# Degrees of a row pair inverted together one slot ahead, masked rows summed on TensorE, two residual buffers, sums and layer norms placed by a table

### Which function is being tuned?

```python
h = relu(layernorm(x))
K = 0.5 * (adj + adj.T) * sigmoid(U @ U.T)          # 2048 x 2048
deg = max(K.sum(-1), 1e-12); d = rsqrt(deg)
x = x + w_scale * ((K * d[:, None] * d[None, :]) @ h)
h = relu(layernorm(x)) @ W
lh = leaky_relu(h, 0.2)
e = (lh @ a_src)[:, None] + (lh @ a_dst)[None, :]
dj = 0.8 * adj + 0.2 * e
att = softmax(where(dj > 0, dj, -1e12), axis=1)      # over the first node axis
x = x + relu(att @ h)
```

### Which lines change?

- Degrees are summed, clamped and raised to -0.5 for two rows at once (three in slot 1, one in slot 8), at the end of the slot that made the rows; scaling and multiplication of these rows follow in the next slot. All K rows and their transposes are made in slots 1 to 7. `left_row` waits for the multiplication of the row whose buffer it takes.
- The masked rows are summed on TensorE: 32 matmuls of a `hidden` tile with the flag column, two columns wide, into `acc0`; ScalarE divides by 2048 and adds the result as the bias of the copy of `acc1`. GpSimd's `lone` and TensorE's four matmuls with a uniform column are gone.
- `x1` has two buffers, and `move_x1` is gone.
- Scaling of mean and variance moves from VectorE to ScalarE. The layer norm of graph b+2 moves from the end of the step into slots 13 to 15; what follows layer 0 (J_AGG and the rest) comes one slot earlier.
- The sums of row 5 on are made in slots 1 to 7, those of the graph after next in slots 8 to 15 and at the end.

```diff
-ROWS_AT = {1: [1, 2], 2: [3, 4], 3: [5, 6], 4: [7, 8], 5: [9, 10], 6: [11, 12], 7: [13, 14],
-           8: [15, 16], 9: [17]}
-K_IN = {r: [r] if r >= REUSE else [r + 1] if r + 1 < REUSE else [] for r in range(TILES)}
...
-J_AGG, J_X1, J_CENTER, J_NORM, J_TURN, J_NEXT = 10, 11, 12, 13, 14, 14
+ROWS_AT = {1: [1, 2, 3]} | {j: [2 * j, 2 * j + 1] for j in range(2, 8)}
+K_IN = {j: [2 * j, 2 * j + 1] for j in range(1, 8)}
+ENDED_AT = {1: [0, 1, 2]} | {j: [2 * j - 1, 2 * j] for j in range(2, 8)} | {8: [TILES - 1]}
+ENDED = [ENDED_AT[j] for j in sorted(ENDED_AT)]
...
+SUMS_AT = {1: units_from((5, 0), (5, 2)), 2: units_from((6, 0), (6, 2)), 3: units_from((7, 0), (7, 2)),
+           4: units_from((8, 0), (9, 1)), 5: units_from((10, 0), (11, 1)), 6: units_from((12, 0), (13, 0)),
+           7: units_from((14, 0), (15, 0))}
+SUMS_AHEAD_AT = {8: units_from((0, 0), (0, 2)), 9: units_from((0, 3), (1, 1)), 10: units_from((1, 2), (1, 2)),
+                 11: units_from((1, 3), (2, 0)), 12: units_from((2, 1), (2, 1)), 13: units_from((2, 2), (3, 0)),
+                 14: units_from((3, 1), (3, 2)), 15: units_from((3, 3), (3, 3))}
+SUMS_AHEAD_END = units_from((4, 0), (4, 2))
...
+J_AGG, J_X1, J_CENTER, J_NORM, J_TURN, J_LEAKY = 9, 10, 11, 12, 13, 14
+J_MEAN0, J_CENTER0, J_NORM0 = 13, 14, 15
...
@@ GpSimd @@
-            def invert_degree(b, r):
-                pool.wait_ge(s_degc, TILES * b + r + 1)
-                nc.gpsimd.tensor_tensor(deg_inv[:, r:r + 1], deg[:, r:r + 1], minus_half[:, r:r + 1],
-                                        ALU.pow).then_inc(s_deg, 1)
+            def invert_degrees(b, rows):
+                r, z = rows[0], rows[-1] + 1
+                pool.wait_ge(s_degc, len(ENDED) * b + ENDED.index(rows) + 1)
+                nc.gpsimd.tensor_tensor(deg_inv[:, r:z], deg[:, r:z], minus_half[:, r:z],
+                                        ALU.pow).then_inc(s_deg, z - r)
...
-            def lone(b):
...
-            def move_x1(b):
...
@@ VectorE @@
-            def degree(b, r):
...
+            def degrees(b, rows):
+                r, z = rows[0], rows[-1] + 1
+                dve.wait_ge(s_drained, work_base(b) + TURN_AT[z])
+                dve.wait_ge(s_k, TILES * b + z)
+                if r == 0 and b > 0:
+                    dve.wait_ge(s_dw, b)
+                nc.vector.tensor_reduce(deg[:, r:z], deg_part[:, 5 * r:5 * z].rearrange("p (r n) -> p r n", n=5),
+                                        AX_X, ALU.add).then_inc(s_degp, 1)
+                dve.wait_ge(s_degp, len(ENDED) * b + ENDED.index(rows) + 1)
+                nc.vector.tensor_scalar(deg[:, r:z], deg[:, r:z], 1e-12, None, ALU.max).then_inc(s_degc, 1)
...
@@ ScalarE @@
+                if r > LEFTS:
+                    act.wait_ge(s_mm0, TILES * b + r - LEFTS + 1)
...
+            def mean_scale(n):
+                act.wait_ge(s_lsum, n + 1)
+                nc.scalar.activation(ln_mean[:, :], ln_mean[:, :], ACT.Copy, scale=1.0 / CH).then_inc(s_mean, 1)
...
+            def lone_out(b):
+                act.wait_ge(s_lone, b + 1)
+                nc.scalar.activation(lone_mean[:, 0:1], acc0[:, 0:1], ACT.Copy, scale=1.0 / NODES).then_inc(s_lmean, 1)
+
             def acc1_out(b):
-                act.wait_ge(s_acc1, b + 1)
-                nc.scalar.activation(left[:, LEAKY_T:LEAKY_T + ROW], acc1[:, :], ACT.Copy).then_inc(s_hpt, 1)
+                act.wait_ge(s_mm1, TILES * (b + 1))
+                act.wait_ge(s_lmean, b + 1)
+                nc.scalar.activation(left[:, LEAKY_T:LEAKY_T + ROW], acc1[:, :], ACT.Identity,
+                                     bias=lone_mean[:, 0:1]).then_inc(s_hpt, 1)
...
@@ TensorE @@
-            def gather_lone(b):
-                pe.wait_ge(s_lsm, b + 1)
-                for q in range(CHUNKS):
-                    m = pe.matmul(chunk_of(acc1, q), lone_sum[:, :], uniform[:, 0:1].to_broadcast([P, CHUNK]),
-                                  start=False, stop=True)
-                m.then_inc(s_acc1, 1)
+            def gather_lone(b, l0):
+                pe.wait_ge(s_flag, b + 1)
+                pe.wait_ge(s_agg, b + 2 if l0 else b + 1)
+                for half in range(2):
+                    for j in range(TILES):
+                        m = pe.matmul(acc0[half * CH:(half + 1) * CH, 0:2], hidden[:, j * CH:(j + 1) * CH],
+                                      flag[:, j:j + 2], start=(j == 0), stop=(j == TILES - 1))
+                m.then_inc(s_lone, 1)
...
@@ TensorE, step @@
-                    gather = (lambda: gather_row(b, j - 2)) if j >= 2 else None
                     if rows:
-                        row(b + 1, rows[0], gather)
-                    elif gather is not None:
-                        gather()
+                        turn_row(b + 1, rows[0], FIRST)
+                    if l0:
+                        for r in ENDED_AT.get(j - 1, []):
+                            multiply_row(b + 1, r)
+                    if j >= 2:
+                        gather_row(b, j - 2)
+                    if rows:
+                        turn_row(b + 1, rows[0], REST)
                     for r in rows[1:]:
-                        row(b + 1, r)
+                        turn_row(b + 1, r, slice(None))
...
                 gather_row(b, TILES - 2)
+                gather_lone(b, l0)
                 gather_row(b, TILES - 1)
-                gather_lone(b)
```

More of the change, by code:

```diff
@@ L118, in gnn_program @@
         x_norm = sb("x_norm", ROW)
-        x1 = sb("x1", ROW)
+        x1 = [sb(f"x1_{i}", ROW) for i in range(2)]
         hidden = sb("hidden", ROW)
@@ L137, in gnn_program @@
         summed = sb("summed", CHUNKS)
-        lone_sum = sb("lone_sum", CH)
-        uniform = sb("uniform", 1)
-        one = sb("one", 1)
+        lone_mean = sb("lone_mean", 1)
         u_sb = src_row[0:RANK, :]
@@ L387, in step @@
                     if l0:
[L388 to L392, removed]
+                        for n in SUMS_AT.get(j, []):
+                            sum_unit(b + 1, n)
                         if j == J_X1:
@@ L401, in step @@
                             sum_unit(b + 2, n)
+                    if l0 and j in ENDED_AT:
+                        invert_degrees(b + 1, ENDED_AT[j])
+                    if more and j == J_NORM0:
+                        normalize(2 * (b + 2))
                 if more:
[L403 to L410, removed]
+                    for n in SUMS_AHEAD_END:
+                        sum_unit(b + 2, n)
                 add_layer1(b, work_base(b + 1) + (W_STEP if l0 else 2))
             nc.gpsimd.memset(minus_half[:, :], -0.5).then_inc(s_const, 1)
-            nc.gpsimd.memset(one[:, :], 1.0).then_inc(s_const, 1)
-            pool.wait_ge(s_const, 3)
+            nc.gpsimd.memset(ln_eps[:, :], 1e-5).then_inc(s_const, 1)
+            pool.wait_ge(s_const, 4)
             center(0, x_in[:, :])
@@ L419, in _ @@
             sum_row(0, 1)
[L420 to L424, removed]
+            for j in range(1, 9):
+                for r in K_IN.get(j, []):
+                    sum_row(0, r)
+                invert_degrees(0, ENDED_AT[j])
             pool.wait_ge(s_cst, 16)
@@ L520, in flags @@
                 dve.wait_ge(s_t, TILES * (b + 1))
-                nc.vector.tensor_tensor(flag[:, :], low[:, :], dst[:, :], ALU.is_ge).then_inc(s_flag, 1)
+                if b > 0:
+                    dve.wait_ge(s_lone, b)
+                nc.vector.tensor_tensor(flag[:, 0:TILES], low[:, :], dst[:, :], ALU.is_ge).then_inc(s_flag, 1)
             def step(b, l0, more):
                 for j in range(1, TILES):
-                    rows = ROWS_AT.get(j, []) if l0 else []
-                    ended = [r - 2 for r in rows]
+                    made = K_IN.get(j, []) if l0 else []
                     if j >= 2:
                         invert(b, j - 2)
-                    if rows and ended[0] >= 0:
-                        degree(b + 1, ended[0])
                     logits(b, j)
-                    if rows[1:] and ended[1] >= 0:
-                        degree(b + 1, ended[1])
+                    if l0 and j == TILES // 2:
+                        degrees(b + 1, ENDED_AT[j])
                     if l0 and j == J_CENTER:
                         dve.wait_ge(s_x1, b + 2)
-                        mean(2 * (b + 1) + 1, x1_next)
+                        mean(2 * (b + 1) + 1, x1[(b + 1) % 2][:, :])
+                    if more and j == J_NORM0:
+                        variance(2 * (b + 2))
                     if j >= 2:
                         masked(b, j - 1, (0, 1))
-                    if l0 and j == TILES - 1:
+                    if l0 and j == J_LEAKY:
                         leaky(b + 1)
@@ L547, in step @@
                     masked(b, j - 1, (2, 3))
-                    for r in rows[1:]:
-                        make_k(b + 1, K_IN.get(r, []))
-                    if more and j == J_NEXT:
+                    make_k(b + 1, made[1:])
+                    if more and j == J_MEAN0:
```

(46 more changed lines are left out.)

154 lines of the change are left out of this document (53 added, 101 removed).

### Where does the old version spend its time?

One profiled execution on the slowest core, in us unless ns is written; L12 is line 12 of the kernel. 1 busy time (PEld: TensorE's weight loads), 2 busy tenths in 40 slices (PEclk: granted clock), 3 DMA queues, 4 the chain that ended last, 5 costly groups with the idle time before them and its releaser, 6 DMA issues. The chain is left out here.

```text
span 1263.8 us, 13829 instructions
## 1 busy us (share of the span) xinstructions
PE 880.7 (70%) x3888; PEld 369.4 (29%) x3888; DVE 1011.5 (80%) x2258; ACT 663.7 (53%) x1546; POOL 897.8 (71%) x582
## 2 busy tenths in 40 slices
PE   8793589465885679655894669846796658947555
PEld 3351234132331224222341324312342213413111
DVE  3422788996989978997889969898789969896994
ACT  5352357543674447553674437743475526755453
POOL 6958986789768887769867897588877698533002
PEclk9796789787996989876996869968898779978767
DMA  6857567865676658665678656775587656443550
GB/s 225 278 171 295 183 221 267 297 238 186 240 290 243 232 203 284 250 240 207 241 254 307 234 200 232 293 250 199 208 280 261 232 207 243 153 152 133 216 184 33
DMA packets 67069, 286.39 MB, mean 227 GB/s; under 512 B 7456, under 2 KB 11680, under 8 KB 50592
## 3 DMA queue, kind: packets, MB, share of 16 engines
q1 hardware_dynamic: 66992, 285.51, 63.5%
HBM read 281.28 MB, written 4.19 MB: 226 GB/s over the span
## 5 line engine op out<-in xcount | busy, mean ns | idle before, releaser
L314 POOL TENSOR_TENSOR k_rows<-pair 128x512 f32<-128x512 f32 (+1 forms) x320 | 463.5, 1471 | 17.9 <-PE work L816 17.9
L697 ACT ACTIVATE exps<-adjt,low 128x512 f32<-128x512 f32 x512 | 332.5, 685 | 153.8 <-DVE adjt L497 153.8
L497 DVE SCALAR_TENSOR_TENSOR adjt<-adjt,dst,exps 128x512 f32<-128x512 f32 x512 | 361.5, 743 | 61.3 <-ACT exps L697 60.1
L912 PE MATMUL acc<-adjt,weighed 128*64 128x512 f32 x1024 | 305.9, 730 | 101.5 <-ACT weighed L708 101.5
L487 DVE CUSTOM_DVE_ANT_0 adjt<-adjt,src_row 128x2048 f32<-128x2048 f32 x128 | 336.8, 2632 | 13.8 <-ACT src_row L677 6.3
L323 POOL TENSOR_TENSOR deg_inv<-deg,minus_half 128x1 f32<-128x1 f32 x128 | 166.1, 1299 | 110.6 <-DVE deg L463 110.6
L452 DVE CUSTOM_DVE_ANT_0 k_rows<-k_rows,gate 128x2048 f32<-128x2048 f32 (+15 forms) x128 | 187.9, 1468 | 43.8 <-POOL k_rows L314 43.8
L837 PE MATMUL acc<-k_rows,scaled 128*64 128x512 f32 (+3 forms) x640 | 188.5, 598 | 46.8 <-ACT scaled L623 46.8
L837 PE MATMUL acc<-left,scaled 128*64 128x512 f32 (+3 forms) x576 | 160.0, 542 | 35.5 <-ACT scaled L623 35.3
L613 ACT ACTIVATE left<-work 128x512 f32<-128x512 f32 (+3 forms) x288 | 147.8, 517 | 35.7 <-PE work L816 35.6
L816 PE MATMUL work<-cst,k_rows 128*128 128x128 f32 x960 | 146.7, 287 | 18.9 <-ACT left L613 9.8
(11 more groups left out here) (63 smaller groups left out, 793.8 us busy)
## 6 DMA issues: line engine op xcount, KB each, us to landing
adjt<-adj_t SPq DMA_DIRECT2D x128, 1024.0 KB, 5.9
pair<-adj_pairs SPq DMA_DIRECT2D x224, 512.0 KB, 4.7
pair<-adj_pairs SPq DMA_DIRECT2D x32, 384.0 KB, 4.7
pair<-adj_pairs SPq DMA_DIRECT2D x32, 256.0 KB, 2.7
x_in<-x_rows SPq DMA_DIRECT2D x8, 512.0 KB, 6.8
pair<-adj_pairs SPq DMA_DIRECT2D x32, 128.0 KB, 2.7
out_rows<-left SPq DMA_DIRECT2D x8, 512.0 KB, 2.7
cst<-consts SPq DMA_DIRECT2D x1, 130.5 KB, 6.8
```

Source lines behind the costliest of these rows:

```text
L314: nc.gpsimd.tensor_tensor(k_rows[:, at:at + w], p[:, 0:w], p[:, w:2 * w], ALU.add).then_inc(s_sum, 1)
L497: nc.vector.scalar_tensor_tensor(a, a, dst[:, j:j + 1], exps[:, (q % 2) * CHUNK:(q % 2 + 1) * CHUNK], ALU.is_lt, ALU.mult, part_sum[:, 4 * ...
L697: nc.scalar.activation(exps[:, (q % 2) * CHUNK:(q % 2 + 1) * CHUNK], adjt[j % ADJT_SLOTS][:, q * CHUNK:(q + 1) * CHUNK], ACT.Exp, bias=low ...
L912: m = pe.matmul(chunk_of(acc1, q), weighed[j % 2][:, :], adjt[j % ADJT_SLOTS][:, q * CHUNK:(q + 1) * CHUNK], start=(j == 0), stop=False)
```

### How long did it take before?

| Measure | Value |
|---|---|
| median of 3 runs | 1263.58 us (1260.65 to 1266.25) |
| the profiled execution: own time | 1265.59 us |
| the profiled execution: span | 1263.8 us |
| VectorE (DVE) busy | 1011.5 us, 80% |
| GpSimd (POOL) busy | 897.8 us, 71% |
| TensorE (PE) busy | 880.7 us, 70% |
| ScalarE (ACT) busy | 663.7 us, 53% |
| mean granted TensorE clock | 0.84 of full |
| DMA | 286.39 MB, mean 227 GB/s |

### What happened to the run time?

Slower: a run takes 8.5% more time than it did.

The kernel became slower: 1371.97 us against 1263.4 us before on the same chips, a ratio of 1.0851 (95% interval 1.0826 to 1.0877). The forecast was 1187 us.

What follows compares the result with a forecast made beforehand. The prediction took VectorE to set the pace in the steps. About 85 us off the eight steps and some 8 us lost in the prologue gave 1263.6 - 85 + 8 = 1187 us, expected between 1155 and 1230.

Steps and rivals of the forecast that it cites:

- its sum for a step: Steps: 11 to 12 us off each of six full steps, 8 off the seventh and 9 off the last.
- some waiting for exponentials: Steps, above all slot 2: VectorE still waits for exponentials, as ScalarE stands behind two multiplications; no size given.
- the engine that sets the pace: Steps: VectorE is busy 127.19 of 148 us, against 117.66 on GpSimd and 106.00 on TensorE.
- the step's end: Passage between steps: taking 12 us off GpSimd ends the step 6 us or so earlier, removing most of VectorE's 4.55 us stop.
- the estimate was 4 to 8: Step's end: 32 narrow matmuls before the last gather take 4 to 8 us on TensorE.
- The 9 us for the last graph: End of the run: 9 us come off the last step, where the folding stands bare.
- the 8.8 us: Steps: VectorE's 8.8 us wait for ScalarE's copies of transposed blocks before a degree mostly goes.
- 4 to 5 us of busy time off VectorE a step: Steps: half the small degree instructions and the scalings of mean and variance leave VectorE, 4 to 5 us a step.
- The rival named in the prediction: Slots 1 to 7: ScalarE's wait delays exponentials over 1.5 us a slot, ending near 1275 us; chance of slower 0.06.
- The prologue: Prologue: loses some 8 us, as TensorE multiplies before transposing the next pair and the degree, power, scaling chain lies bare.

### Why was the prediction wrong?

The prediction was 1187 us, 6% faster, with 90% on faster. The kernel became 8.5% slower, 1371.97 us. The main cause is that the change puts work that others wait for behind work that they do not need, in three in-order lists, and VectorE waits for it. Its waits are 30.4 us in a step of 157 us, where they were 19 in a step of 148, and its busy time fell by only 1.8 us. The step of the prediction that failed is its sum for a step: it had gains only, 11 to 12 us, and put what the new orders in the lists of TensorE, ScalarE and GpSimd cost at nothing, apart from some waiting for exponentials to which it gave no number. The steps lost 11.3 us each instead. The three places, with what each gave back when it was undone:

- **TensorE's order in a slot, about 50 us.** Both multiplications of ended rows stand before the gather and before the second half of the next row's transposes. They wait for scaled tiles; the gather and the transposes do not. So the work runs in a closed ring: a slot's copies need its transposes, its degrees the copies, its powers and scaled tiles the degrees, the next slot's multiplications the scaled tiles, and the next transposes stand behind the multiplications. With it slots 5 to 9 grow from 39.5 to 47.9 us, and adjacency tiles are asked for late. With five buffers for transposed rows and the gather and transposes first, the kernel took 1323.7 us, 47 us less than with the buffers alone and 48 less than the change, with slots 5 to 9 at 42.5 us. (The kernels with five buffers use the gate of tile row 0 for tile rows 1 and 2 of K, for room; their instructions are the same.) The prediction took VectorE as the engine that sets the pace from the average of a step. In slots 5 to 9 of the kernel before TensorE was the busiest, 37.5 us of 39.8 against VectorE's 34.1, so that there was hardly room in its list for a wait; after, it was busy for 39.8 us of 48.1.
- **The scaling of mean and variance on ScalarE, 30 us.** It was meant to relieve VectorE of instructions of some 0.2 us each. But every scaled value is awaited by GpSimd, and ScalarE comes to it later in its list. In the prologue it stands behind the gates of two rows, and the first layer norm starts at 16.3 us and not at 8.6. With the inversion in slot 1 moved already, putting the scaling back took the kernel from 1347.24 to 1317.54 us. VectorE's busy time fell by it, from 999.9 to 986.5 us, instead of growing: its logits and gate products, and GpSimd's work, took less time each where the layer norm fell in another place. That they overlap less is the likely reason; no run shows it by itself.
- **GpSimd's order in slot 1, 25 us.** Three sums of a row that is needed a slot later stand before the power of the first three degrees. The power ends 7.8 us after the degrees are ready, and VectorE stops for 7.9 us in slot 2. With the power first the kernel took 1347.24 us.

All three undone together (with the five buffers and the gate as said) gave 1261.41 us, which is the time before; so together they are as large as the whole difference between the two kernels. They are not all that the schedule costs, since another part of the change gains 28 us, as the next point shows.

**Masked rows on TensorE and two residual buffers.** The prediction gave the step's end 6 us or so. In the steps the mechanism was right and the size near: alone on the kernel before they gave 1235.51 us, 28 us less, and 4.9 us a step. The narrow matmuls took about 3.5 us a step against 12 us on GpSimd; the estimate was 4 to 8, from no row. The 9 us for the last graph, "where the folding stands bare at the end", failed: with these parts alone it took 5.4 us longer, 120.8 us for 115.4. Bare, GpSimd's masking and folding took only 5.0 us, and 61 of the narrow matmuls took 6.21 us at a granted clock of 0.50. In the changed kernel the steps' gain is spent at once, since the next step's first multiplication waits for GpSimd's power.

**"Degrees are asked for at the end of a slot, when the copies have long landed, so most of the 8.8 us should go."** This step failed. It took the copies' times from the kernel before, where TensorE's order was different. The copies are filled by TensorE, and its list had been rearranged by the same change. Measured, 5.1 us of this wait stayed, 6.5 us were added to the wait for exponentials, and 9.9 us of waits came for things that VectorE had hardly waited for. The forecast took 4 to 5 us of busy time off VectorE a step and measured 1.8. Half of the degree instructions did go, but the products with the gate grew from 187.9 to 211.9 us over the run, and GpSimd's 320 sums from 463.5 to 544.7 us; both engines' instructions are long where they meet.

**The rival named in the prediction** was ScalarE's wait for the multiplication of a row three back, with a time of 1275 us. That wait exists, 89.2 us over the run, but it binds nothing: with five buffers it is gone and the kernel took 1371.1 us against 1371.97. VectorE then waits for degrees instead of exponentials. It was priced as a cost that adds to the slots, when it was one of two waits that end within the same ring. The right direction got 6% because only one cost was looked for, and in the wrong list; even there the time was put at 1275 us.

**The prologue** was forecast to lose 8 us and lost 21.4 in the two profiles compared. Of these 7.6 are the scaling on ScalarE, which the prediction did not see. The remainder is mostly the chain through degree, power, scaling and multiplying that lies bare once a pair, as forecast. Its size is known to some 7 us only: the same prologue reached the first logits at 149.4 us in one profile and at 155.8 and 156.0 in two others, which leaves 7 to 14 us against the 8 of the forecast.

**What stays open.** With all three undone, the kernel is 26 us slower than the one with the step's end alone changed (1261.41 against 1235.51 us). In the two profiles 7.8 are in the prologue and 19 in the steps (142.7 against 140.0 us each), and the last graph is 3.6 us shorter. The stretches point to slots 5 to 9 (42.9 against 39.6 us), where all transposes now fall in slots 1 to 7, and to slots 10 to 15 (49.4 against 46.6 us), where more of the layer norms now lies; slots 0 to 4 are 3.9 us shorter. No run undid these placements.

TensorE's lower clock (0.79 for 0.84 over the run) was not varied by itself. With the same 4336 matmul instructions it was busy for 917.5 us, and for 891.5 with the step's end alone changed, so at the lower clock its work took longer. In slots 5 to 9, where most of a step's loss lies, this can be little of the 8.2 us: TensorE's busy time there grew by 2.3 us, at a granted clock of 0.93 and not 1.00. After the long stop at the step's start the clock is low, but it was there before too: 0.50 in the 20 us around the old stop. The waits came with the change, and the clock fell with the waits; how much it adds is open.

### What carries over to other kernels?

When work is batched or moved to a later slot, write down for each in-order engine what stands directly ahead of every item that another engine waits for, and ask whether that can itself be late. Put what is awaited and has its inputs first; put what waits for a fresh result last. A semaphore wait that is long in the profile is not yet a cost: remove it alone, and see whether the wait moves to the next item of the same ring. A few tenths of a microsecond taken off the busiest engine can be lost many times over if the engine that takes them gets to them later. And ask which engine is tight slot by slot: the busiest one over a step need not be the busiest where the change acts.

### What was not expected of the hardware?

The power of one degree per partition took mostly either 0.55 us or about 2.6 us on GpSimd. Every one of over 2 us overlapped a logits instruction of VectorE or a long product with the gate. In the timeline of the kernel before:

```profile
615.92 2.29 DVE L487 CUSTOM_DVE_ANT_0 adjt<-adjt,src_row 128x2048 f32<-128x2048 f32 x1
615.99 2.63 POOL L323 TENSOR_TENSOR deg_inv<-deg,minus_half 128x1 f32<-128x1 f32 x1 [5.32 <-DVE deg L463]
...
620.66 0.75 DVE L497 SCALAR_TENSOR_TENSOR adjt<-adjt,dst,exps 128x512 f32<-128x512 f32 x1 [0.85 <-ACT exps L697]
621.06 0.55 POOL L323 TENSOR_TENSOR deg_inv<-deg,minus_half 128x1 f32<-128x1 f32 x1
```

The power that began 0.07 us after the logits ended 0.41 us after them. The one that ran beside a masked product, whose second operand is in PSUM, took 0.55 us. The other way round, logits beside GpSimd's work took up to 3.8 us and not 2.29 in a step of the kernel before. The Trainium skill, page "SBUF — State Buffer", section "SBUF: two separate sides", says that VectorE and GpSimd share a pair of ports as an exclusive lock that an instruction holds to its end, and that, among others, a VectorE instruction with two inputs in SBUF takes part in it against a GpSimd one that reads SBUF. The rows above agree. So pairing the degrees saved more on GpSimd than half of its instructions: 166.1 us in 128 powers became 54.0 us in 64 (0.70 us for two undisturbed, 0.86 for three). GpSimd did not get ahead by it: it was idle for 243.0 us before these powers, waiting for degrees, against 110.6 before.
